# Strips of the adjacency in pairs of 256 nodes, with 1 KB column pieces and one chain for the degrees of two strips

### Which function is being tuned?

```python
# layer 0: K = 0.5*(adj + adj^T) * sigmoid(U @ U.T); d = rsqrt(max(K.sum(-1), eps))
#          x += w_scale * (d * K * d) @ h
# layer 1: A = adj + I; x += (A @ h) / A.sum(-1)
# layer 2: three graph convolutions: H = relu(adj @ (X @ Wm.T) + X @ Ws.T + b), the last without relu
# layer 3: x += (adj / max(adj.sum(-1), 1)) @ h
h = jnp.maximum(_layernorm(x, axis=-1), 0.0)
x = x + _L0_gnn_ref(h, adj, L0_gnn_U, L0_gnn_w_scale)
...
```

### What does the change do?

A pair of strips now covers 256 nodes, strip 2j the even ones and strip 2j+1 the odd ones. Units run in the order even, odd of the first 1024 columns, then even, odd of the second. The columns of two units come in one run of two transfers with pieces of 256 floats (1 KB) where there were 128; TensorE picks every second column when it transposes and in the right operand of every product. The rows ring has eight slots for six. `yT` and `tmp` are gone: folds and the scratch of the layer norms use `hT`, with waits for that. GpSimd makes the degrees of two strips in one chain, behind the fourth unit of the pair, with two columns in each step. The K products of a pair follow later and together. `VECTOR_RUNS` is empty, so the branches on it do nothing.

```diff
-NAT, COL, TURNED = 6, 4, 2
+
+UNITS, STRIPS, RUNS = 32, 16, 16
+
+
+NAT, COL, TURNED = 8, 4, 2
 HEAD_COL = COL + TURNED
-TILES_AHEAD = NAT // 2
-UNITS, STRIPS = 32, 16
-HEAD_LAG = 4
+
+
+TILES_AHEAD = 5
+IN_TILES = STRIPS - TILES_AHEAD
+KPROD_LAG = (7, 8)
...
-XNORM_AT = (1, 28)
-LAST_KPROD_AT = 67
+KPROD_AFTER = 6
+XNORM_AT = (1, 4)
 COEF_AT = 67
-K_FOLD_AT, K_ROWS_AT, K_NORM_AT = 68, 69, (69, 78)
+K_FOLD_AT, K_ROWS_AT, K_NORM_AT = 68, 69, (69, 74)
...
-        done = u - 1 - HEAD_LAG
-        if done >= 0 and done % 2 == 0:
-            head.append(("kprod", 0, done // 2))
+        head += [("kprod", 0, i) for i in range(STRIPS) if i // 2 * 4 + KPROD_LAG[i % 2] == u]
...
-                if i and i - 1 not in (follows - 2, follows - 1):
-                    behind[first + at + 3].append(("kprod", k, i - 1))
-            behind[first + LAST_KPROD_AT].append(("kprod", k, STRIPS - 1))
...
-    x_v = x.rearrange("b (t p) c -> b p t c", p=P)
-    out_v = out.rearrange("b (t p) c -> b p t c", p=P)
+
+    x_v = x.rearrange("b (j p e) c -> b p j e c", p=P, e=2)
+    out_v = out.rearrange("b (j p e) c -> b p j e c", p=P, e=2)
...
+    def strip_of(u):
+        return u // 4 * 2 + u % 2
+
+    def half_of(u):
+        return u // 2 % 2
...
-        uT = sb("uT", [P, 2, N], F16)
+
+        uT = sb("uT", [P, N], F16)
+        uT_chunks = sb("uT_chunks", [P, 2, CHUNK], F16)
+
         hT = sb("hT", [P, 2, CHUNK])
-        yT = sb("yT", [P, 2, CHUNK])
-        tmp = sb("tmp", [P, H, C])
...
-            return rows.rearrange("p (k e n) -> p e k n", e=2, n=P)[:, e, :, :]
+            return rows.rearrange("p (n e) -> p e n", e=2)[:, e, :]
...
+        def left_u(u, e):
+
+            nodes = uT[e * C:(e + 1) * C, u // 4 * 2 * P:(u // 4 + 1) * 2 * P]
+            return nodes.rearrange("c (n e) -> c e n", e=2)[:, u % 2, :]
+
+        def scratch(g):
+            return hT[:, g, :].rearrange("p (t c) -> p t c", c=C)
...
+                        for q in range(2):
+                            o = h * PAIR + q * CHUNK
+                            sp.dma_start(col[:, s + q, :].rearrange("p (t m) -> p t m", m=2 * P),
+                                         adj[k, o:o + CHUNK, 2 * j * P:2 * (j + 1) * P]
+                                         .rearrange("(t p) m -> p t m", p=P)).then_inc(col_loaded[s], 16)
...
+                        last = n - NAT
+                        sp.wait_ge(k_used, last // UNITS * STRIPS + strip_of(last % UNITS) + 1)
...
+                    rows = adj[k, 2 * j * P:2 * (j + 1) * P, h * PAIR:(h + 1) * PAIR]
+                    sp.dma_start(rows_of(k, u), rows.rearrange("(p e) n -> p e n", e=2)[:, e, :])\
+                        .then_inc(nat_loaded[nat_slot(k, u)] if in_ring(k, u) else head_loaded[u], 16)
...
-            def degree(k, i):
-                strips = k * STRIPS + i
-                count = [strips * 9]
+            def degree(k, j):
+
+                pairs = k * STRIPS // 2 + j
+                count = [pairs * 13]
 
                 def then(ins):
                     count[0] += 1
                     ins.then_inc(pool_step, 1)
                     pool.wait_ge(pool_step, count[0])
 
-                v, r, q, p = (tiny[:, j:j + 1] for j in range(4))
-                d = dcol[:, i:i + 1]
-                pool.wait_ge(k_ready, 2 * strips + 2)
-                then(nc.gpsimd.tensor_tensor(v, kdeg[:, i, 0:1], kdeg[:, i, 1:2], ALU.add))
+                v, r, q, p = (tiny[:, n, :] for n in range(4))
+                d = dcol[:, 2 * j:2 * j + 2]
+                pool.wait_ge(k_ready, k * UNITS + 4 * j + 4)
+                then(nc.gpsimd.tensor_tensor(v, kdeg[:, 2 * j:2 * j + 2, 0], kdeg[:, 2 * j:2 * j + 2, 1], ALU.add))
                 then(nc.gpsimd.tensor_scalar(v, v, 0.5, DEG_EPS, ALU.mult, ALU.max))
                 then(nc.gpsimd.tensor_scalar(r.bitcast(I32), v.bitcast(I32), -0.5, RSQRT_BITS, ALU.mult, ALU.add))
-                then(nc.gpsimd.tensor_scalar(q, r, r, v, ALU.mult, ALU.mult))
+                then(nc.gpsimd.tensor_tensor(q, r, r, ALU.mult))
+                then(nc.gpsimd.tensor_tensor(q, q, v, ALU.mult))
                 then(nc.gpsimd.tensor_scalar(p, q, 3 / 8, -5 / 4, ALU.mult, ALU.add))
-                then(nc.gpsimd.tensor_scalar(p, p, q, 15 / 8, ALU.mult, ALU.add))
+                then(nc.gpsimd.tensor_tensor(p, p, q, ALU.mult))
+                then(nc.gpsimd.tensor_scalar(p, p, 15 / 8, None, ALU.add))
                 then(nc.gpsimd.tensor_tensor(r, p, r, ALU.mult))
-                then(nc.gpsimd.tensor_scalar(q, r, r, v, ALU.mult, ALU.mult))
+                then(nc.gpsimd.tensor_tensor(q, r, r, ALU.mult))
+                then(nc.gpsimd.tensor_tensor(q, q, v, ALU.mult))
                 then(nc.gpsimd.tensor_scalar(p, q, -0.5, 1.5, ALU.mult, ALU.add))
-                assert count[0] == strips * 9 + 9
-                if i % H == 0:
-                    pool.wait_ge(hk_ready, k * 2 + i // H + 1)
-                if strips >= 2:
-                    pool.wait_ge(k_used, strips - 1)
-                nc.gpsimd.tensor_tensor(d, p, r, ALU.mult).then_inc(d_ready, 1)
-                pool.wait_ge(d_ready, strips + 1)
-                nc.gpsimd.tensor_scalar(xs[:, i % 2, :], hk[:, i, :], d, None, ALU.mult).then_inc(dh_ready, 1)
+                if 2 * j % H == 0:
+                    pool.wait_ge(hk_ready, k * 2 + 2 * j // H + 1)
+                then(nc.gpsimd.tensor_tensor(d, p, r, ALU.mult))
+                assert count[0] == pairs * 13 + 13
+                for i in (2 * j, 2 * j + 1):
+                    if pairs:
+                        pool.wait_ge(k_used, k * STRIPS + i - 1)
+                    nc.gpsimd.tensor_scalar(xs[:, i % 2, :], hk[:, i, :], dcol[:, i:i + 1], None, ALU.mult)\
+                        .then_inc(dh_ready, 1)
 
             for k in range(B):
-                for i in range(STRIPS):
-                    degree(k, i)
+                for j in range(STRIPS // 2):
+                    degree(k, j)
...
+                    if p == MEAN and b:
+                        act.wait_ge(x_final, (b - 1) * 2 + g + 1)
+                    if p == MEAN and b + 1 < B:
+                        act.wait_ge(hk_ready, (b + 1) * 2 + g + 1)
+                    if p == MESSAGES and b + 1 < B:
+                        act.wait_ge(norm_ready, norm_n["norm", b + 1, K_PRODUCT, g])
+                    if p == K_PRODUCT and b:
+                        act.wait_ge(norm_ready, norm_n["norm", b - 1, CONV2, g])
                     src = kacc[g] if p == K_PRODUCT else pacc[g]
                     if p == CONV2:
-                        nc.scalar.activation(yT[:, n % 2, :], src[:, :], ACT.Identity, bias=bcol[:, L - 1:L])\
+                        nc.scalar.activation(hT[:, g, :], src[:, :], ACT.Identity, bias=bcol[:, L - 1:L])\
...
-                    s = col_slot(k, u)
-                    pe.wait_ge(col_loaded[s], 16 * col_count(k, u))
-                    for j in range(H):
-                        mm = nc.tensor.transpose(unit_pair(k, u)[:, j * P:(j + 1) * P],
-                                                 col[:, s, j * P:(j + 1) * P], ident[:, :])
+                    s = col_slot(k, u // 2)
+                    pe.wait_ge(col_loaded[s], 16 * col_count(k, u // 2))
+                    blocks = col[:, s:s + 2, :].rearrange("p s (t m e) -> p e (s t) m", e=2, m=P)
+                    for t in range(H):
+                        mm = nc.tensor.transpose(unit_pair(k, u)[:, t * P:(t + 1) * P], blocks[:, u % 2, t, :],
+                                                 ident[:, :])
```

More of the change, by code:

```diff
@@ L40 @@
 FOLLOW = {
-    MEAN: [("fold", 0, 11), ("rows", 0, 12), ("norm", 0, 12), ("fold", 1, 15), ("product", 2, 15), ("rows", 1, 15),
+    MEAN: [("fold", 0, 11), ("rows", 0, 12), ("norm", 0, 12), ("fold", 1, 15), ("product", 0, 15), ("rows", 1, 15),
            ("strip", 0, 15), ("turn", 0, 15), ("stores", 0, 15), ("product", 1, 15), ("adds", 0, 15), ("msg", 0, 15),
@@ L75, in schedule @@
             head.append(("xscale", 0, 1))
-        done = u - 1 - HEAD_LAG
-        if done >= 0 and done % 2 == 0:
-            head.append(("kprod", 0, done // 2))
+        head += [("kprod", 0, i) for i in range(STRIPS) if i // 2 * 4 + KPROD_LAG[i % 2] == u]
     head += [("add", 0, UNITS - 1), ("sim", 0, UNITS - 1), ("mult", 0, UNITS - 1), ("coef", 0)]
-    head += [("kprod", 0, i) for i in range(STRIPS) if 2 * i + 1 + HEAD_LAG > UNITS - 1]
+    head += [("kprod", 0, i) for i in range(STRIPS) if i // 2 * 4 + KPROD_LAG[i % 2] > UNITS - 1]
     head += [("fold", 0, K_PRODUCT, g) for g in range(2)]
@@ L97, in schedule @@
                                "adds": both("add", k, follows), "mults": both("mult", k, follows),
-                               "product": [("kprod", k, follows - g)]}[name]
+                               "product": [("kprod", k, g)]}[name]
                 else:
@@ L108, in schedule @@
```

(180 more changed lines are left out.)

83 lines of the change are left out of this document (39 added, 44 removed).

### Where does the old version spend its time?

One profiled execution on the slowest core, in us unless ns is written; L12 is line 12 of the kernel. 1 busy time (PEld: TensorE's weight loads), 2 busy tenths in 40 slices (PEclk: granted clock), 3 DMA queues, 4 the chain that ended last, 5 costly groups with the idle time before them and its releaser, 6 DMA issues.

```text
span 1904.8 us, 26992 instructions
## 1 busy us (share of the span) xinstructions
PE 1826.8 (96%) x10056; PEld 754.4 (40%) x10056; DVE 1082.1 (57%) x1979; ACT 837.3 (44%) x1142; POOL 475.5 (25%) x1416
## 2 busy tenths in 40 slices
PE   5768999999999999999999999999999999999898
PEld 3333444334443444434443334433444334433332
DVE  7777455765466554665547654477546765463303
ACT  8863465225642355524554245532555235540000
POOL 3651233112330133311332124310243113330000
PEclk8999999999999999999999999999999999999999
DMA  9973698978989699996899978998798978968000
GB/s 309 340 241 119 214 304 270 402 260 259 314 280 416 214 288 296 305 397 216 283 291 340 349 237 285 298 364 312 234 294 277 409 236 278 296 209 339 1 1 11
DMA packets 385460, 513.81 MB, mean 270 GB/s; under 512 B 47282, under 2 KB 309554, under 8 KB 370994
## 3 DMA queue, kind: packets, MB, share of 16 engines
q1 hardware_dynamic: 352930, 394.50, 64.1%
q10 hardware_dynamic: 32400, 117.59, 15.3%
HBM read 390.40 MB, written 121.63 MB: 269 GB/s over the span
## 4 chain that ended last, share of the span: by engine, by line
PE 86%; DVE 7%; issue 2%; ACT 2%; POOL 2%; DMA 0%; DVEq 0%; POOLq 0%
PE pacc L784 57%; PE unit L702 11%; PE kacc L728 10%; PE unit L715 3%; PE pacc L761 2%; PE pacc L754 2%; PE pacc L737 1%; DVE stat L646 1%; DVE xb L628 1%; DVE tmp L627 1%; DVE xb L629 1%; DVE tmp L625 1%; DVE nat L601 0%; ACT uT L444 0%; DVE tmp L544 0%
## 5 line engine op out<-in xcount | busy, mean ns | idle before, releaser
L784 PE MATMUL pacc<-aT,stat 128*64 128x512 f32 x5120 | 1167.0, 598 | 6.3 <-issue 5.0
L784 PEld LDWEIGHTS pacc<-aT,stat 128*64 128x64 f32 x5120 | 345.5, 137 | 664.2 <-issue 660.2
L601 DVE TENSOR_TENSOR nat<-nat,col 128x1024 f32<-128x1024 f32 x224 | 264.6, 1221 | 209.6 <-ACT col L476 208.6
L608 DVE SCALAR_TENSOR_TENSOR nat<-nat,unit 128x1024 f32<-128x1024 f32 x228 | 269.3, 1218 | 174.9 <-ACT unit L486 174.7
L486 ACT ACTIVATE unit<-unit 128x1024 f32<-128x1024 f32 x246 | 238.2, 1008 | 292.3 <-PE unit L715 292.3
L476 ACT ACTIVATE col<-unit 128x1024 f32<-128x1024 f32 x224 | 217.4, 1021 | 268.7 <-PE unit L702 268.2
L411 POOL TENSOR_TENSOR tiny<-kdeg 128x1 f32<-128x1 f32 x128 | 36.5, 285 | 1009.9 <-DVE nat L608 973.7
L702 PE MATMUL unit<-ident,col 128*128 128x128 f32 x1968 | 248.2, 279 | 16.1 <-DVE aT L608 6.8
L702 PEld LDWEIGHTS unit<-ident,col 128*128 128x128 f32 x1968 | 217.1, 142 | 102.9 <-DVE nat L608 50.2
L461 ACT ACTIVATE nat<-nat 128x1024 f32<-128x1024 f32 x230 | 240.8, 1055 | 0.2 <-DMA nat<-in_adj 0.2
L728 PE MATMUL kacc<-nat,xs 128*64 128x512 f32 x920 | 219.2, 597 | 5.2 <-POOL xs L427 5.2
(11 more groups left out here) (99 smaller groups left out, 1150.4 us busy)
## 6 DMA issues: line engine op xcount, KB each, us to landing
col<-in_adj SPq DMA_DIRECT2D x256, 512.0 KB, 8.7
nat<-in_adj SPq DMA_DIRECT2D x230, 512.0 KB, 5.6
turned_adj<-col ACTq DMA_DIRECT2D x224, 512.0 KB, 7.8
aT<-turned_adj SPq DMA_DIRECT2D x56, 2048.0 KB, 15.2
aT<-in_adj SPq DMA_DIRECT2D x26, 512.0 KB, 8.5
xb<-in_x SPq DMA_DIRECT2D x8, 512.0 KB, 10.1
out<-xb SPq DMA_DIRECT2D x16, 256.0 KB, 10.3
aT<-in_L_gnn_U ACTq DMA_DIRECT2D x1, 128.0 KB, 3.1
```

The costliest lines, as they stand in the source:

```text
L601: nc.vector.tensor_tensor(rows, rows, turned_rows, ALU.add).then_inc(sum_ready, 1)
L608: nc.vector.scalar_tensor_tensor(rows, rows, 1.0, unit_pair(k, u)[:, :], ALU.mult, ALU.mult, accum_out=kdeg[:, u // 2, u % 2:u % 2 + 1]).t ...
L784: mm = nc.tensor.matmul(pacc[g][e * C:(e + 1) * C, :], rows[:, t, :], tiles_of(aT[:, t, g * PAIR:(g + 1) * PAIR], e), start=(first and t = ...
```

### What were the times without the change?

| | before |
|---|---|
| median of 3 runs | 1907.49 us (1905.83 to 1908.33) |
| the profiled execution: its time, its span | 1906.57 us, 1904.8 us |
| busy: TensorE, VectorE, ScalarE, GpSimd | 96%, 57%, 44%, 25% |
| chain that ended last: TensorE, VectorE | 86%, 7% |
| mean granted TensorE clock | 0.989 |
| HBM read, written | 390.40 MB, 121.63 MB |
| DMA packets, those under 2 KB | 385460, 309554 |

### What happened to the run time?

New time over old: 1.0568, so slower.

| | before | after |
|---|---|---|
| median of 4 runs | 1907.91 us (1905.83 to 1908.70) | 2016.18 us (2013.17 to 2018.51) |
| ratio, 95% interval | | 1.0568 (1.0550 to 1.0587) |
| span of the profiled execution | 1904.8 us | 2013.9 us |
| TensorE busy, idle | 1826.8, 78.0 us | 1935.2, 78.7 us |
| GpSimd busy | 475.5 us | 307.3 us |

A forecast was written before the change was run, and what follows sets the result against it. TensorE was taken to bound the kernel, busy in 96% of the span. Sum: 1907.5 + 10 + 1.9 + 1.5 - 3 - 3 = 1915 us, stated as 1913, range 1896 to 1930; faster 0.32, same 0.18, slower 0.50.

The forecast's parts named there:

- Interleaved reads of 8 bytes for all products I take as free.: Right operands of all TensorE products: reading them interleaved was put at no cost, 0 us in the sum.
- transposes, products and evictions keep their numbers: Behind 180 us: these counts stay unchanged, with 27 us of TensorE idle time left, most of it behind evictions.
- the sum took 3 us off: Behind 180 us: 3 us less, for TensorE's later waits on GpSimd.
- 10 us for a longer chain on GpSimd: Head: GpSimd's chain takes 7.2 us for 5.7, some 1.5 us more for each of seven pairs.
- 1.9 for the added product at the end: End of the head: the last pair adds one K product, 1.9 us more.
- 1.5 for the first columns: Start of the head: the first 1 MB of columns costs about 1.5 us more.
- 3 back from DMA: Head: shorter column transfers and freer DMA may give back 3 us.
- eight tensor-tensor steps for three: GpSimd's chain in the head: more steps of the held-up kind, priced as one more hold-up of part of an add.
- the 12.0 of the sum: Head before the change: chain, K product, transposes, copy, sigmoid and multiplication sum to 12.0 us for four units; 12.4 seen.
- the strongest way to the other side: Head paced by DMA: 1 KB pieces raise 340 GB/s to 400, head ends 10 us earlier, 1898 us; faster overall 0.32.

### Why was the prediction wrong?

The prediction was 1913 us, 1896 to 1930, with slower the likeliest; measured 2016.18 for 1907.91. The direction was right and the size was not, by two steps. A third step, in the head, came out by luck.

The main cause of the 108 us is that TensorE now reads every second float in all its large products and transposes: with those reads made contiguous again the changed kernel fell by 67 us, to 1949.02. Of the rest, about 9 us lie in the head and about 30 in small waits behind it and what goes with them.

**Step that failed first: "Interleaved reads of 8 bytes for all products I take as free."** This is the main cause of the outcome. The change lets TensorE take every second float of a row in each product and in each transpose. With one line changed in the old kernel, so that products read every second float, it took 1972.58 us for 1911.45; with both kinds of reads made contiguous in the changed kernel, it fell from 2016.18 to 1949.02 us. 80 products in a row take 18.31 us strided and 17.34 contiguous, at the same granted clock of 1.00 (the 2.4 GHz level), and 16 transposes 2.18 for 1.97 us, with weight loads of 209 ns for 142. TensorE had 6144 such products (records of the trace, two for each matmul) and was busy 96% of the time, so there was next to no idle time to hide it in. The step "transposes, products and evictions keep their numbers" was true of their count, and the count was taken for the cost.

The Trainium skill, page "SBUF — State Buffer", section "Door 1: The DMA port swizzle", says that SBUF has lines of 16 bytes and that two hits on a line give full bandwidth, so that a step of up to four float32 is free. By that rule the strided products would have cost nothing; every second float is two hits a line, and so is a pair of floats and a gap, and both took 18.3 us for 17.34. Here the measurement decides: free it is not, by 5.6%. The same passage of the Trainium skill says that each access that crosses to a new line pays a penalty. By an estimate from its 16 bytes, 512 floats with gaps lie on 256 lines and in blocks on 128. The lines would fit that pieces of 4 and 8 bytes cost the same, as both use half of each line; that link is argued, not shown.

**Step that failed second: the waits behind the head, where the sum took 3 us off.** There the changed kernel with contiguous reads still takes 33.8 us more than the old one (1801.4 for 1767.6 us). Two kinds of wait are new. The K products of a pair stand six groups behind the second strip's transposes, and GpSimd's one chain for two strips ends up to 1.0 us after that: 22 waits, 14.0 us. And since products now come in twos, some gaps between the similarity and the next transposes lost the product that stood in them, so that the transposes come before the multiplication has freed their PSUM pair: 28 waits, 10.3 us, where the old kernel has one of 3.5. Behind such a wait 16 transposes also take 0.26 us more (2.23 for 1.97), 7 us in all; K products take 3.65 us with a wait or without. That leaves 6 of the 33.8 us without a traced place, which is about what single executions of the old kernel differ by (1907.58 to 1913.22 us on one chip). The first kind is shown by moving the products one group back, nothing else: all but one of the waits went, and the time fell by 17.6 us, to 1931.37. The second kind is read from the trace, where gaps with a product show no wait; no run took it alone away.

In the changed kernel itself these waits come to 12.8 us (7.9 and 4.9), about half, which fits a slower TensorE that arrives later. The two causes hide one another, and the single effects don't add: products contiguous saved 48.5 us, transposes 14.7, both 67.

**Near by luck: the head.** The sum for it was 10 us for a longer chain on GpSimd, 1.9 for the added product at the end and 1.5 for the first columns, less 3 back from DMA, 10.4 in all; measured 11.3. But the chain grew by 0.36 us a pair and not by 1.5: from the end of a multiplication to the K product it takes 6.06 us (88.94 to 95.00) where it took 5.70 (87.74 to 93.44). The prediction counted eight tensor-tensor steps for three as the kind that VectorE's add holds up. The trace shows that a step of either kind is held when it falls beside that add, and two of a chain are, in both kernels. Still a round of the loop, four units, takes 14.0 us for 12.0 (from one multiplication to the fourth after it, 87.72 to 101.74, and 86.52 to 98.50 before). Most of that is a term that the prediction put at nothing: the first K product of a pair takes 3.51 us for 1.94 (3.2 to 3.7 us in six of the first seven pairs), at a granted clock of 0.53 for 1.00, so mostly at the 1.2 GHz level. With contiguous reads it takes 3.27 us in the same place, so the stride is not the reason. TensorE had stood idle for 1.02 us just before it, but for 1.33 in the old kernel, where the clock stayed; why it fell in one alone is open.

From the first multiplication to the last it took 107.85 us after (20.39 to 128.24) and 97.47 before (24.05 to 121.52), 10.4 more, which equals the 10 of the forecast without its reason. The end cost 4.6 instead of 1.9: from the start of the last multiplication to the end of the K products 11.9 us for 7.3, since the two products, behind 3.84 us of idle time, ran at a granted clock of 0.57 and took 6.35 us for 16 records, where 3.82 is their time in mid-kernel. The start was wrong in sign: the multiplications begin 3.7 us earlier, although the first columns are 1 MB; why was not tested. The loop before was read as 12.4 us for four units; in its even stretch it is 11.95 to 11.98, which the 12.0 of the sum meets.

**Right: the faster column transfers bring nothing.** DMA's share in the head fell from 0.99 to 0.82, the packets of the whole kernel by 38%, and the head grew. So the strongest way to the other side, a head paced by DMA that ends 10 us earlier, did not happen: the loop through GpSimd's chain and TensorE paces it.

### What carries over to other kernels?

When a change touches the operands of the instruction that fills the bounding engine, price the access pattern before anything else: 5.6% of a step that runs 6144 times is worth more than any wait in the trace before (18.4 us in all for the largest). An interleave that makes DMA pieces longer moves the cost from an engine with slack to the one without, if TensorE has to undo it; here TensorE had its old rate back when it read contiguous halves of 128 nodes from the same pieces of 1 KB. No run does that with the nodes in their right order. And where small steps are laid between groups by hand, check after a regrouping which gaps have lost their filler, for a wait of 0.36 us ahead of 16 transposes costs 0.6. Last, compare a forecast term by term: the head's sum came within 1 us while its largest term had the wrong reason.

### What did the runs show of the hardware?

- A float32 right operand read in pieces of 4 bytes (every second float) or of 8 bytes slows matmuls of 512 columns alike: 80 took 18.3 us, and 17.34 in pieces of 512 bytes. The float16 weights of the similarity, which also became every second column, show nothing (77.2 us for 77.0 in 492 matmuls).
- A weight load of 128 x 128 float32 took 209 ns from every second column and 142 from neighbours; the transposes that it belongs to grew by 13 ns each.
- 16 transposes took 2.23 us behind a wait of 0.36 us and 1.97 behind other work; 16 records of products with 512 columns took 3.65 us behind a wait of 0.83 us and without one.
- A small GpSimd step that starts beside VectorE's add of 1.22 us (two inputs in SBUF) lasts until about the end of the add, whether it is tensor-tensor or tensor-scalar. Between 20 and 400 us of both kernels, the 47 steps that started more than 0.15 us before the end of such an add took 1.05 to 1.49 us. Beside VectorE's multiplication, which has one input in PSUM, the same steps took 0.19 to 0.45 us. One held tensor-scalar step of the kernel before, and the add beside it:

```profile
68.28 1.22 DVE L601 TENSOR_TENSOR aT<-aT 128x1024 f32<-128x1024 f32 x1
...
68.42 1.13 POOL L413 TENSOR_SCALAR tiny<-tiny 128x1 int32<-128x1 int32 x1
```
